# Layer 0 experts: a region of rows per expert, routing in two batches, and another engine for the first split

## The chip, the cores and the metric

One core of a Trainium2 chip. The metric is the time on the device of one execution, in microseconds (us). Times of several runs are told by their median.

## The reference

A two-layer network over two sequences of 1024 rows of 256 numbers. The part that matters here is the feed-forward half of layer 0, a mixture of 8 experts of which each row uses two:

```python
scores = xf @ Wg
ew, ei = jax.lax.top_k(scores, TOP_K)          # TOP_K = 2 of 8 experts
ew = jax.nn.softmax(ew, axis=-1)
cw = jnp.zeros((T, E)).at[jnp.arange(T)[:, None], ei].set(ew)
for e in range(E):
    h = jax.nn.silu(xf @ w1[e]) * (xf @ w3[e])
    y = y + cw[:, e:e + 1] * (h @ w2[e])
```

Ahead of it stand an attention block and a layer norm with scale and shift; behind it comes layer 1, with another attention and four mixture layers. All numbers are float32.

## The kernel before

The kernel is written engine by engine; each engine runs its own list of instructions in order, and semaphores join them. The 2048 rows are 16 tiles of 128 rows, 8 to a sequence ("batch"). Float32 products are made from high and low parts, so every weight is split into a high part (a copy in float32r) and a low part (weight minus high).

The experts of layer 0 go like this. ScalarE normalises the tiles into `HF`, VectorE scales them (`ffn_scale`, recorded as L579), GpSimd shifts them (L583), TensorE transposes them and makes the logits, 8 numbers a row (L1793). VectorE then routes: it finds the two best experts of each row (L1372 to L1388), TensorE counts with a triangle and a matrix of ones how many rows before this one chose the same expert (L1798, L1799), and VectorE sums these counts over the tiles (`PRE`, L1399), adds up how many slots of 128 rows each expert needs (`OF`, L1405), and so has the row of a table in DRAM for each row and choice (`IX`, L1413). The experts' rows lie packed there: 39 slots of 128 rows, so an expert's first row depends on the counts of all rows of both batches.

GpSimd scatters the rows into `slot_in` with 32 indirect DMAs, two for each tile (L810), when the whole of `IX` is there. Ahead of that it has split the low parts of the first expert's three weights (L784) and issued the loads of the second's (L799). Behind it VectorE makes the tables that say which expert a slot uses (to L1437).

The slot loop then runs over 39 slots: SyncE loads the slot's rows into `XT` (L652), TensorE transposes them (L1806), multiplies them by w1 and w3 (recorded as L1613, with all products in high and low parts), and by w2; SyncE stores the result (L662). The load of slot s + 2 stands in SyncE's queue behind the store of slot s - 1. TensorE reads from SBUF, with two register loads a slot and part (`weights_of`, L1811 and L1812), which half of the weight buffer a slot uses. At the end GpSimd gathers each row's two results (L841).

SyncE fills `slot_in` with zeros at the start of the kernel (L624), by DMAs of 256 rows. ScalarE waits for these zeros before it writes the tile that they are copied from, at L978.

Of the kernel before, what the change touches and what calls it, by code (L numbers as in the profile page):

```python
# [5 lines left out]
F32 = mybir.dt.float32  # L6
# [3 lines left out]
I32 = mybir.dt.int32  # L10
ALU = mybir.AluOpType
# [3 lines left out]
P = 128  # L15
# [19 lines left out]
ZEROINGS = SLOTS // 2 + 1  # L35
# [28 lines left out]
def adaln_kernel(nc, x, cT0, wmod0, wqkv0, bqkv0, wo0, bo0, wg, w1, w3, w2,  # L64
                 cT1, wmod1, wqkv1, wo1, gamma, beta, gw1, ew1, consts, out):
    ctx = ExitStack()
    with ctx:
# [11 lines left out]
        slot_in = nc.dram_tensor("slot_in", [SLOTS * SLOT, D], F32, kind="Internal").ap()  # L79
        slot_out = nc.dram_tensor("slot_out", [SLOTS * SLOT, D], F32, kind="Internal").ap()  # L80
# [85 lines left out]
        PF = sb("PF", [P, 2, T], F32, sf)  # L166
        SN = sb("SN", [P, SLOTS + 1], F32, sf)
# [14 lines left out]
        PAD = sb("PAD", [P, 490], F32, sf)  # L182
# [417 lines left out]
        def _(sp):  # L600
# [21 lines left out]
            zrows = slot_in[0:SLOTS // 2 * 2 * P, :].rearrange("(c p r) d -> c p (r d)", p=P, r=2)  # L622
            for c in range(SLOTS // 2):
                sp.dma_start(zrows[c], zero_rows).then_inc(zeroed, 16)  # L624
            sp.dma_start(slot_in[(SLOTS - 1) * P:SLOTS * P, :], zero_rows[:, 0:D]).then_inc(zeroed, 16)
# [24 lines left out]

            def slot_rows(s):
                sp.dma_start(XT[:, s % 2, :], slot_in[s * SLOT:(s + 1) * SLOT, :]).then_inc(xs_load[s % 2], 16)  # L652

            sp.wait_ge(scattered, 16 * 2 * T)
            slot_rows(0)
            slot_rows(1)
            for s in range(SLOTS):
                if s + 2 < SLOTS:
                    sp.wait_ge(xs_tr, s + 1)
                    slot_rows(s + 2)  # L660
                sp.wait_ge(y_evac, s + 1)
                sp.dma_start(slot_out[s * SLOT:(s + 1) * SLOT, :], YO[:, s % 2, :]).then_inc(y_out[s % 2], 16)  # L662
# [35 lines left out]
        def _(pool):  # L698
# [88 lines left out]
            def next_raw(p, n):  # L787
# [8 lines left out]
                w = (w1, w3, w2)[n]  # L796
                src = w[1] if p == 0 else w[bass.ds(expert_at[p + 1], 1), :, :]
                src = src.rearrange("(k p) n -> p k n", p=P) if p == 0 else src.rearrange("a (k p) n -> p (a k) n", p=P)
# [14 lines left out]
            pool.wait_ge(idx_ready, 3)  # L813
            for p in range(1, E0):
# [5 lines left out]
                for n in range(3):  # L820
                    if p >= 2:
# [7 lines left out]
                        pool.wait_ge(wr_next[n], 16 * p)  # L829
# [7 lines left out]
            for t in range(T):  # L837
                if t >= 2:
                    pool.wait_ge(g_used, t - 1)
                for c in range(2):  # L840
                    pool.indirect_dma_start(G0[:, t % 2, c, :], None, slot_out[:, :],  # L841
# [28 lines left out]
        def _(act):  # L870
# [159 lines left out]
            for n in range(3):  # L1030
                act.wait_ge(wr_next[n], 16)
                act.activation(split_weights(n, 1)[0], raw_weights(n), ACT.Copy).then_inc(ws_hi, 1)
# [69 lines left out]
        def _(dve):  # L1102
# [253 lines left out]
            for t in range(T):  # L1356
                ffn_scale(0, t, HF[:, t, :])
            spread(1)
# [9 lines left out]
            dve.tensor_scalar(SN[:, 24:SLOTS + 1], CST[:, C_SLOT:C_SLOT + SLOTS + 1 - 24], 24.0, None, ALU.add)  # L1368
            link(dve.memset(OF[:, :], 0.0))
            modulation_gate(1)  # L1370
            dve.wait_ge(lg_mm, T)
            link(dve.tensor_copy(LG[:, :, 0:E0], PS[:, 6, 0:T * E0].rearrange("p (t e) -> p t e", t=T)))  # L1372
            for t in range(T):
                last = dve.max(T8[:, t, :], LG[:, t, 0:E0])
            link(last)

            dve.tensor_copy(R2[:, :, 0:2], T8[:, :, 0:2])
            dve.tensor_copy(R1[:, :, 0:1], T8[:, :, 0:1])
            link(dve.tensor_tensor(WT[:, 1, :], T8[:, :, 1], T8[:, :, 0], ALU.subtract))
            dve.tensor_copy(WT[:, 1, :], WT[:, 1, :]).then_inc(gate_in, 1)  # L1380
            for t in range(T):
                dve.match_replace(RP[:, t, :], R2[:, t, :], LG[:, t, :], -BIG)
                last = dve.match_replace(RP1[:, t, :], R1[:, t, :], LG[:, t, :], -BIG)
            link(last)
            dve.tensor_tensor(MM[:, :, :], RP[:, :, 0:E0], LG[:, :, 0:E0], ALU.not_equal).then_inc(route_in, 1)
            link(dve.tensor_tensor(A0[:, :, :], RP1[:, :, 0:E0], LG[:, :, 0:E0], ALU.not_equal))
            dve.wait_ge(route_in, 1)
            link(dve.tensor_tensor(A1[:, :, :], MM[:, :, :], A0[:, :, :], ALU.subtract))  # L1388

            dve.wait_ge(gate_exp, 1)  # L1390
            link(dve.tensor_scalar(WT[:, 1, :], WT[:, 0, :], 1.0, None, ALU.add))
            link(dve.reciprocal(W01[:, 0, :], WT[:, 1, :]))
            link(dve.tensor_tensor(W01[:, 1, :], W01[:, 0, :], WT[:, 0, :], ALU.mult))

            dve.wait_ge(route_mm, 1)
            dve.tensor_copy(WIN[:, :, :], PS[:, 7, 0:T * E0].rearrange("p (t e) -> p t e", t=T))
# [611 lines left out]
```

## Time and profile before

| | us |
|---|---|
| median of 3 runs | 2229.58 (2228.79 to 2229.98) |
| profiled execution, its own time | 2228.1 |
| span of its instructions | 2226.7 |
| TensorE busy | 1880.4 (84%) |
| VectorE busy | 1326.3 (60%) |
| ScalarE busy | 671.4 (30%) |
| GpSimd busy | 616.9 (28%) |

The profile is of one execution. Its own time is 1.4 us more than the span, and 1.5 us below the median of the runs. Starts are counted from the span's beginning. Busy shares are of the whole span, and so say little about a stage of 100 us; the rows further down are from that stage.

### The profile page before, as it was taken

Reading aid. Unit: us, or ns where it says so; the run is one execution under the profiler, and the core shown is the slowest. Engines: PE = TensorE matmul, PEld = TensorE weight load, DVE = VectorE, ACT = ScalarE, POOL = GpSimd, SP = SyncE. Lnnn points to the kernel's source line nnn. Section 1 sums busy time; section 2 is a strip of 40 time slices with the busy share of each in tenths; the row PEclk is TensorE's granted clock in tenths of the full one; section 3 lists DMA queues with packets and bytes.
Section 4 is the critical chain, followed back from the end, with each engine's and each line's share of the span. In section 5 each row is a group of like instructions: output and inputs, shape, how many; then the busy total and the mean of one; then the engine's idle time right before and its main releaser. Section 6 shows DMA issues by size and latency. Waiting matters only on the chain.

```text
span 2226.7 us, 30621 instructions
## 1 busy us (share of the span) xinstructions
PE 1880.4 (84%) x9990; PEld 1396.1 (63%) x9990; DVE 1326.3 (60%) x3168; ACT 671.4 (30%) x1215; POOL 616.9 (28%) x928
## 2 busy tenths in 40 slices
PE   4799878997169999961788788699999999999998
PEld 3554465445158899951534544478878877887886
DVE  7776267645523333346655645676676666667667
ACT  2445543564222222224654555310010011001000
POOL 5212351224645545025333433311101001010100
PEclk8889997997579999985899989799999999999999
DMA  4000000001233322121000000100000000000001
GB/s 172 1 3 2 2 1 2 3 3 64 97 98 94 115 82 81 32 81 43 1 1 1 1 1 1 53 20 28 19 20 29 19 19 20 29 19 20 29 9 38
DMA packets 49526, 75.19 MB, mean 34 GB/s; under 512 B 5780, under 2 KB 39318, under 8 KB 49400
## 3 DMA queue, kind: packets, MB, share of 16 engines
q1 hardware_dynamic: 42632, 45.88, 6.4%
q0 software_dynamic: 6768, 27.66, 3.9%
q8 instruction: 75, 1.23, 0.2%
q14 instruction: 51, 0.42, 0.1%
HBM read 56.74 MB, written 16.78 MB: 33 GB/s over the span
## 4 chain that ended last, share of the span: by engine, by line
PE 70%; DVE 15%; ACT 6%; issue 4%; POOL 3%; DMA 1%; DVEq 0%; SPq 0%; POOLq 0%; ACTq 0%
PE PS L1613 46%; PE PS L1743 6%; PE PS L1730 6%; PE PS L1650 4%; DVE MP L1244 3%; ACT PR L969 2%; PE PS L1701 2%; POOL slot_in L810 1%; PE PS L1837 1%; DVE AC L1546 1%; ACT KA L941 1%; PE PS L1624 1%; DMA ON<-slot_out,IX 1%; PE PS L1634 1%; PE PS L1654 1%
## 5 line engine op out<-in xcount | busy, mean ns | idle before, releaser
L1546 DVE SCALAR_TENSOR_TENSOR AC<-PS,WP,AC 128x256 f32<-128x256 f32 x896 | 392.7, 479 | 204.4 <-PE PS L1613 199.2
L1613 PE MATMUL PS<-EH,XH 128*128 128x512 f32 x1024 | 410.3, 401 | 0.3
L1613 PE MATMUL PS<-EH,XL 128*128 128x512 f32 x1024 | 404.8, 395 | 0.0
L1613 PE MATMUL PS<-EL,XH 128*128 128x512 f32 x1024 | 404.6, 395 | 0.0
L969 ACT ACTIVATE PR<-PS 128x1024 f32<-128x1024 f32 (+4 forms) x448 | 269.4, 655 | 233.6 <-PE PS L1730 231.5
L769 POOL TENSOR_SCALAR_AFFINE_SELECT PR<-PR 128x128 f32<-128x128 f32 x512 | 147.2, 292 | 393.4 <-ACT PR L969 321.1
L857 POOL TENSOR_TENSOR EL<-ER,EH 128x1024 fp32r<-128x1024 f32 x32 | 77.3, 2416 | 638.6 <-ACT EH L1066 638.6
L1244 DVE TENSOR_REDUCE MP<-PS 128x1 f32<-128x512 f32 (+3 forms) x384 | 198.1, 552 | 75.1 <-PE PS L1654 50.1
L1613 PEld LDWEIGHTS PS<-EH,XH 128*128 128x128 f32 x1024 | 193.3, 189 | 45.2 <-DVE AC L1546 2.1
L1613 PEld LDWEIGHTS PS<-EH,XL 128*128 128x128 f32 x1024 | 193.2, 189 | 45.0
L1613 PEld LDWEIGHTS PS<-EL,XH 128*128 128x128 f32 x1024 | 193.5, 189 | 41.8
L1066 ACT ACTIVATE EH<-ER 128x1024 fp32r<-128x1024 f32 x32 | 34.0, 1061 | 535.1 <-PE PS L1613 535.1
L1613 PE MATMUL PS<-WB,XTH 128*128 x624 | 183.0, 374 | 2.1 <-DVE XTL L1441 1.1
L1743 PE MATMUL PS<-PR,V 128*17 128x512 f32 (+3 forms) x1536 | 148.8, 490 | 1.5 <-POOL PR L769 1.5
L1730 PE MATMUL PS<-Q,KA 128*128 128x512 f32 (+3 forms) x384 | 131.5, 400 | 16.6 <-DVE PR L1302 10.6
L1730 PE MATMUL PS<-Q,KB 128*128 128x512 f32 (+3 forms) x384 | 128.4, 389 | 15.4 <-ACT PR L969 8.1
L1613 PEld LDWEIGHTS PS<-WB,XTH 128*128 128x128 f32 x624 | 113.9, 189 | 17.5 <-issue 2.7
L1730 PEld LDWEIGHTS PS<-Q,KA 128*128 128x128 f32 x384 | 67.2, 195 | 85.7 <-ACT PR L969 46.4
L1613 PE MATMUL PS<-WB,XTL 128*128 x312 | 114.9, 368 | 0.0
L1613 PE MATMUL PS<-WB,HH 128*128 x546 | 104.6, 292 | 6.7 <-issue 5.1
L1450 DVE TENSOR_TENSOR GG<-PS,SI 128x512 f32<-128x512 f32 x78 | 48.7, 625 | 100.9 <-PE PS L1613 100.9
L1701 PE MATMUL PS<-CST,PR 128*128 128x128 f32 x512 | 83.6, 319 | 23.6 <-POOL PR L757 15.0
(281 smaller groups left out, 3028.7 us busy)
## 6 DMA issues: line engine op xcount, KB each, us to landing
ER<-in_ew SPq DMA_DIRECT2D x64, 256.0 KB, 2.8
R<-in_w POOLq DMA_DIRECT2D x14, 896.0 KB, 5.1
RW<-in_w POOLq DMA_DIRECT2D x7, 896.0 KB, 5.7
XT<-slot_in SPq DMA_DIRECT2D x39, 128.0 KB, 2.2
slot_out<-YO SPq DMA_DIRECT2D x39, 128.0 KB, 1.7
slot_in<-OT SPq DMA_DIRECT2D x19, 256.0 KB, 7.3
X<-in_x SPq DMA_DIRECT2D x1, 2048.0 KB, 11.5
out_x<-OUT_T SPq DMA_DIRECT2D x16, 128.0 KB, 1.7
```

The lines of the kernel that those rows point to most:

```text
L769: pool.affine_select(out=diag, in_=diag, compare_op=ALU.is_ge, fill=0.0, base=0, pattern=[[1, P]], channel_multiplier=-1).then_inc(p_mask. ...
L857: pool.tensor_tensor(EL[:, par, :, :, :], ER[:, par, :, :, :], EH[:, par, :, :, :].bitcast(F32), ALU.subtract).then_inc(er_lo, 1)
L969: act.activation(PR[:, k % 2, j, k * P:S], src, ACT.Exp if L == 0 else ACT.Square, scale=1.0 if L else 0.25).then_inc(p_act.sem, 1)
L1066: act.activation(EH[:, par, :, :, :], ER[:, par, :, :, :], ACT.Copy).then_inc(er_hi, 1)
L1244: dve.tensor_reduce(MP[:, j, i, c:c + 1], PS[:, bank[key], 0:w], AX_X, ALU.max).then_inc(max_red.sem, 1)
L1450: dve.tensor_tensor(GG[:, c0:c0 + w], PS[:, 2 * h + 1, 0:w], SI[:, c0:c0 + w], ALU.mult).then_inc(up_gate, 1)
L1546: dve.scalar_tensor_tensor(out=acc, in0=PS[:, 2 + t % 4, e * D:(e + 1) * D], scalar=weights[:, t, e:e + 1], in1=acc, op0=ALU.mult, op1=ALU ...
L1613: ins = pe.matmul(out_, a, w, start=first and n == 0, stop=last and n == len(pairs) - 1, skip_group_check=True)
L1650: ins = pe.matmul(PS[:, to, 0:w], Q[:, pair, i * P:(i + 1) * P], keys[:, pair, c0:c0 + w], start=True, stop=not last, skip_group_check=True)
L1701: ins = pe.transpose(PS[:, 6 + h, a * P:(a + 1) * P], src[t % 2][:, 2 * pair:2 * pair + 2, :].rearrange("p h c -> p (h c)"), ident)
L1730: ins = pe.matmul(PS[:, to, lo - 512 * c:512], keys[:, pair, k * P:(k + 1) * P], Q[:, pair, lo:hi], start=True, stop=True)
L1743: ins = pe.matmul(PS[32 * j:32 * j + HD + 1, 4 + c, lo - 512 * c:512], V[:, k, 4 * g + j, :], PR[:, k % 2, j, lo:hi], start=k == 0, stop=k ...
```

## The change

Each expert gets a region of 2048 rows of its own in one table `slot_mem`, with 1024 rows behind the last region for slots that hold nothing. A row's place no longer depends on other experts' counts, so the two batches are routed and scattered one by one. The slot loop now has to look up where each slot's rows begin (`RWI`): SyncE reads it into a register before each load and each store. The table is 17408 rows and not 4992, and so 68 DMAs of zeros instead of 20. VectorE makes the first expert's low parts at the end of its routing, and SyncE loads the second expert's weights behind them. VectorE's set-up of the routing tables moves ahead of the scales; `spread`, `modulation_gate` and the gates' weights move behind the routing.

```diff
-ZEROINGS = SLOTS // 2 + 1
+REGION = T * P
+SLOT_ROWS = E0 * REGION + 1024
+ZEROINGS = SLOT_ROWS // 256
...
+            for n, w in enumerate((w1, w3, w2)):
+                sp.wait_ge(ws_lo, n + 1)
+                sp.dma_start(raw_weights(n).rearrange("p (k n) -> p k n", k=HC if n == 2 else KC),
+                             w[1].rearrange("(k p) n -> p k n", p=P)).then_inc(wr_load[n], 16)
+
+            def slot_at(s):
+                return sp.value_load(RWI[0:1, s:s + 1], min_val=0, max_val=SLOT_ROWS - SLOT)
+
             def slot_rows(s):
-                sp.dma_start(XT[:, s % 2, :], slot_in[s * SLOT:(s + 1) * SLOT, :]).then_inc(xs_load[s % 2], 16)
-
+                sp.dma_start(XT[:, s % 2, :], slot_mem[bass.ds(slot_at(s), SLOT), :]).then_inc(xs_load[s % 2], 16)
+
+            sp.wait_ge(idx_ready, 4)
             sp.wait_ge(scattered, 16 * 2 * T)
             slot_rows(0)
             slot_rows(1)
...
+                row = slot_at(s)
                 sp.wait_ge(y_evac, s + 1)
-                sp.dma_start(slot_out[s * SLOT:(s + 1) * SLOT, :], YO[:, s % 2, :]).then_inc(y_out[s % 2], 16)
+                sp.dma_start(slot_mem[bass.ds(row, SLOT), :], YO[:, s % 2, :]).then_inc(y_out[s % 2], 16)
...
             ffn_shifts(0, lambda t: HF[:, t, :])
-            for n in range(3):
-                low_weights_of(0, n)
-                next_raw(0, n)
-            pool.wait_ge(idx_ready, 1)
             pool.wait_ge(zeroed, 16 * ZEROINGS)
             for t in range(T):
+                pool.wait_ge(idx_ready, t // TB + 1)
                 for c in range(2):
-                    pool.indirect_dma_start(slot_in[:, :], bass.IndirectOffsetOnAxis(ap=IX[:, c, t:t + 1], axis=0),
+                    pool.indirect_dma_start(slot_mem[:, :], bass.IndirectOffsetOnAxis(ap=IX[:, c, t:t + 1], axis=0),
                                             HF[:, t, :], None).then_inc(scattered, 16)
...
+            def place(b):
+
+                half = slice(b * TB, (b + 1) * TB)
+                dve.wait_ge(route_mm, b + 1)
+                dve.tensor_tensor(WIN[:, half, :], PS[:, 6 + b, 64:64 + TB * E0].rearrange("p (t e) -> p t e", t=TB),
+                                  EB[:, None, :].to_broadcast([P, TB, E0]), ALU.add)
+                link(dve.tensor_copy(TOT[:, half, :], PS[:, 6 + b, 128:128 + TB * E0].rearrange("p (t e) -> p t e", t=TB)))
+                for t in range(b * TB, (b + 1) * TB):
+                    link(dve.tensor_tensor(PRE[:, t + 1, :], PRE[:, t, :], TOT[:, t, :], ALU.add))
...
+            for n in range(3):
+                dve.wait_ge(ws_hi, n + 1)
+                hi, lo = split_weights(n, 0)
+                dve.tensor_tensor(lo, raw_weights(n), hi.bitcast(F32), ALU.subtract).then_inc(ws_lo, 1)
...
+            for b in range(B):
+                pe.wait_ge(route_in, b + 1)
+                half = slice(b * TB * E0, (b + 1) * TB * E0)
+                pe.matmul(PS[:, 6 + b, 64:64 + TB * E0], CST[:, C_TRI:C_TRI + P], chosen[:, half], start=True, stop=True)
```

How the lists of instructions move, at three places.

VectorE between the scales (`HF`) and the first index table (`IX`), before (the 32 rows `MATCH_REPLACE` left out):

```order
L579 TENSOR_TENSOR HF<-HF,MOD 128x256 x16
L1120 COPY CB<-CS 128x512
L1359 MEMSET LG 128x256
...
L1380 COPY WT<-WT 128x16
...
L1391 TENSOR_SCALAR WT<-WT 128x16
...
L1399 TENSOR_TENSOR PRE<-PRE,TOT 128x8 x16
...
L1412 TENSOR_REDUCE PF<-PA 128x32
L1413 CAST IX<-PF 128x32
```

And in the changed kernel, where `IX` of the first batch is followed by the same 17 rows for the second:

```order
L1375 TENSOR_SCALAR EB<-CST 128x8
L584 TENSOR_TENSOR HF<-HF,MOD 128x256 x16
L1378 MEMSET OF 128x9
L1384 COPY LG<-PS 128x8x8
...
L1409 TENSOR_TENSOR PRE<-PRE,TOT 128x8 x8
...
L1413 TENSOR_REDUCE PF<-PA 128x2x8
L1414 CAST IX<-PF 128x2x8
L1384 COPY LG<-PS 128x8x8
```

The set-up now stands ahead of the scales, the gates' weights (`WT`) are gone from the way to `IX`, and the sum over tiles (`PRE`) has 8 steps on that way and not 16.

GpSimd from the shifts to the second expert's first weight, before:

```order
L583 TENSOR_TENSOR HF<-HF,MOD 128x256 x16
L784 TENSOR_TENSOR WB<-R,WB 128x1792
L799 DMA R<-in_w 128x2x896
L784 TENSOR_TENSOR WB<-R,WB 128x1792
L799 DMA R<-in_w 128x2x896
L784 TENSOR_TENSOR WB<-RW,WB 128x1792
L799 DMA RW<-in_w 128x7x256
L810 DMA slot_in<-HF,IX 4992x256 x32
L816 TENSOR_LOAD LII
```

And now:

```order
L588 TENSOR_TENSOR HF<-HF,MOD 128x256 x16
L819 DMA slot_mem<-HF,IX 17408x256 x32
L825 TENSOR_LOAD LII
L825 ISA x2
L798 TENSOR_TENSOR WB<-R,WB 128x1792
```

The three splits and the three loads ahead of the scatters are gone from GpSimd's list.

SyncE in the slot loop, one store and the load behind it, before:

```order
L662 DMA slot_out<-YO 128x256
L652 DMA XT<-slot_in 128x256
L662 DMA slot_out<-YO 128x256
L652 DMA XT<-slot_in 128x256
```

And now:

```order
L676 DMA slot_mem<-YO 128x256
L661 TENSOR_LOAD RWI
L661 ISA x2
L664 ISA
L664 DMA XT<-slot_mem 128x256
L661 TENSOR_LOAD RWI
L661 ISA x2
```

A register load stands between a store and the load of rows behind it; the one for the next store stands behind that load.

## Rows read from the trace of the kernel before

**Rows 1.** The page's first line.

```profile
span 2226.7 us, 30621 instructions
```

**Rows 2.** Chain that ended last, 555 to 650 us: start, length, what.

```profile
by line: POOL slot_in L810 31.1%; PE PS L1613 16.0%; issue 13.0%; DVE WT L1391 4.9%; PE PS L1793 4.6%; DVE R L1377 3.1%; DVE PRE L1399 3.0%; PE PS L1634 2.7%; DMA slot_in<-HF,IX 2.5%; DVE RP L1383 2.4%; DVE RP L1382 2.4%; DMA XT<-slot_in 2.
...
560.35 1.52 PE PS L1793 x8
...
625.37 2.41 DMA slot_in<-HF,IX
627.79 2.13 DMA XT<-slot_in
```

**Rows 3.** Timeline of GpSimd, 518 to 640 us: start, length, instruction, idle before.

```profile
562.44 3.97 POOL L784 TENSOR_TENSOR WB<-R,WB 128x1792 fp32r<-128x1792 f32 x1 [5.67 <-ACT WB L1004]
...
585.67 1.12 POOL L810 DMA_INDIRECT slot_in<-HF,IX  x1 [7.07 <-DVE IX L1413]
587.10 1.00 POOL L810 DMA_INDIRECT slot_in<-HF,IX  x1 [0.30 <-issue]
...
625.37 0.97 POOL L810 DMA_INDIRECT slot_in<-HF,IX  x1 [0.30 <-issue]
```

**Rows 4.** Timeline of VectorE, 540 to 592 us.

```profile
555.43 0.43 DVE L579 TENSOR_TENSOR HF<-HF,MOD 128x256 f32<-128x256 f32 x1 [0.67 <-ACT HF L892]
...
556.19 0.27 DVE L1359 MEMSET LG<- 128x256 f32 x1
...
557.26 0.42 DVE L1140 TENSOR_SCALAR GT<-PS 128x256 f32<-128x256 f32 x1
...
563.51 2.93 DVE L1377 COPY R<-T 128x32 f32<-128x32 f32 x1
...
571.46 0.41 DVE L1385 TENSOR_TENSOR MM<-RP,LG 128x128 f32<-128x128 f32 x1
...
572.43 4.66 DVE L1391 TENSOR_SCALAR WT<-WT 128x16 f32<-128x16 f32 x1
...
577.62 0.29 DVE L1396 COPY WIN<-PS 128x128 f32<-128x128 f32 x1
...
578.15 3.18 DVE L1399 TENSOR_TENSOR PRE<-PRE,TOT 128x8 f32<-128x8 f32 x16
...
583.56 0.29 DVE L1407 TENSOR_TENSOR POS<-WIN,PRE 128x128 f32<-128x128 f32 x1
...
585.19 0.18 DVE L1413 CAST IX<-PF 128x32 uint32<-128x32 f32 x1
...
591.06 0.17 DVE L1437 CAST LII<-LIF 128x16 int32<-128x16 f32 x1
```

**Rows 5.** Timeline of TensorE, the two routing products.

```profile
571.92 0.80 PE L1798 MATMUL PS<-MM,CST 128*128 128x128 f32 x2 [10.06 <-DVE MM L1385]
572.51 0.64 PE L1799 MATMUL PS<-MM,CST 128*128 128x128 f32 x2
```

**Rows 6.** Timelines of GpSimd and VectorE at the gathers, about 1018 us.

```profile
1017.74 1.02 POOL L841 DMA_INDIRECT ON<-slot_out,IX  x1 [0.30 <-issue]
1019.06 2.17 POOL L841 DMA_INDIRECT ON<-slot_out,IX  x1 [0.30 <-issue]
...
1018.65 1.76 DVE L1167 TENSOR_TENSOR WL<-PR,WH 128x1536 fp32r<-128x1536 f32 x1
```

**Rows 7.** Register loads of `weights_of`; the chain at 761 us; the load of rows issued at 756.16 us.

```profile
L1811 PEldq TENSOR_LOAD <-PAR x78: 296/303/493, 630.1 to 968.2; - x78
...
761.22 1.03 issue
...
DMA to landing us min/median/max: 4.4/4.4/4.4
```

**Rows 8.** The zeroing DMAs of L624, and SyncE's next DMA.

```profile
10.18 15.26 SPq L624 DMA_DIRECT2D slot_in<-OT  x19
...
119.64 0.51 SPq L634 DMA_DIRECT2D max_rows<-MT  x1
```

More of the change, by code:

```diff
@@ L621, in _ @@
             sp.wait_ge(zero_t, 1)
-            zrows = slot_in[0:SLOTS // 2 * 2 * P, :].rearrange("(c p r) d -> c p (r d)", p=P, r=2)
-            for c in range(SLOTS // 2):
+            zrows = slot_mem.rearrange("(c p r) d -> c p (r d)", p=P, r=2)
+            for c in range(ZEROINGS):
                 sp.dma_start(zrows[c], zero_rows).then_inc(zeroed, 16)
-            sp.dma_start(slot_in[(SLOTS - 1) * P:SLOTS * P, :], zero_rows[:, 0:D]).then_inc(zeroed, 16)
             for b in range(B):
@@ L1355, in _ @@
             modulation_rows(1)
-            for t in range(T):
-                ffn_scale(0, t, HF[:, t, :])
-            spread(1)
             dve.memset(LG[:, :, :], BIG)
@@ L1368, in _ @@
             dve.tensor_scalar(SN[:, 24:SLOTS + 1], CST[:, C_SLOT:C_SLOT + SLOTS + 1 - 24], 24.0, None, ALU.add)
+            dve.tensor_scalar(EB[:, :], CST[:, C_SLOT:C_SLOT + E0], float(REGION), None, ALU.mult)
+            for t in range(T):
+                ffn_scale(0, t, HF[:, t, :])
             link(dve.memset(OF[:, :], 0.0))
-            modulation_gate(1)
-            dve.wait_ge(lg_mm, T)
-            link(dve.tensor_copy(LG[:, :, 0:E0], PS[:, 6, 0:T * E0].rearrange("p (t e) -> p t e", t=T)))
@@ L1373, in _ @@
[L1373 to L1392, printed above, removed]
@@ L1393, in _, with choose @@
-            link(dve.tensor_tensor(W01[:, 1, :], W01[:, 0, :], WT[:, 0, :], ALU.mult))
-            dve.wait_ge(route_mm, 1)
-            dve.tensor_copy(WIN[:, :, :], PS[:, 7, 0:T * E0].rearrange("p (t e) -> p t e", t=T))
-            link(dve.tensor_copy(TOT[:, :, :], PS[:, 7, P:P + T * E0].rearrange("p (t e) -> p t e", t=T)))
-            for t in range(T):
-                link(dve.tensor_tensor(PRE[:, t + 1, :], PRE[:, t, :], TOT[:, t, :], ALU.add))
+            def choose(b):
+                dve.wait_ge(lg_mm, (b + 1) * TB)
+                half = slice(b * TB, (b + 1) * TB)
+                link(dve.tensor_copy(LG[:, half, 0:E0], PS[:, 6 + b, 0:TB * E0].rearrange("p (t e) -> p t e", t=TB)))
+                for t in range(b * TB, (b + 1) * TB):
+                    last = dve.max(T8[:, t, :], LG[:, t, 0:E0])
+                link(last)
+                dve.tensor_copy(R2[:, half, 0:2], T8[:, half, 0:2])
+                link(dve.tensor_copy(R1[:, half, 0:1], T8[:, half, 0:1]))
+                for t in range(b * TB, (b + 1) * TB):
+                    last = dve.match_replace(RP[:, t, :], R2[:, t, :], LG[:, t, :], -BIG)
+                link(last)
+                dve.tensor_tensor(MM[:, half, :], RP[:, half, 0:E0], LG[:, half, 0:E0], ALU.not_equal).then_inc(route_in, 1)
+                for t in range(b * TB, (b + 1) * TB):
+                    last = dve.match_replace(RP1[:, t, :], R1[:, t, :], LG[:, t, :], -BIG)
+                link(last)
+                link(dve.tensor_tensor(A0[:, half, :], RP1[:, half, 0:E0], LG[:, half, 0:E0], ALU.not_equal))
+                dve.wait_ge(route_in, b + 1)
+                link(dve.tensor_tensor(A1[:, half, :], MM[:, half, :], A0[:, half, :], ALU.subtract))
@@ new lines, in place @@
+            def place(b):
+                half = slice(b * TB, (b + 1) * TB)
+                dve.wait_ge(route_mm, b + 1)
+                dve.tensor_tensor(WIN[:, half, :], PS[:, 6 + b, 64:64 + TB * E0].rearrange("p (t e) -> p t e", t=TB),
+                                  EB[:, None, :].to_broadcast([P, TB, E0]), ALU.add)
+                link(dve.tensor_copy(TOT[:, half, :], PS[:, 6 + b, 128:128 + TB * E0].rearrange("p (t e) -> p t e", t=TB)))
+                for t in range(b * TB, (b + 1) * TB):
+                    link(dve.tensor_tensor(PRE[:, t + 1, :], PRE[:, t, :], TOT[:, t, :], ALU.add))
+                link(dve.tensor_tensor(POS[:, half, :], WIN[:, half, :], PRE[:, half, :], ALU.add))
+                dve.tensor_tensor(PA[:, 0, half, :], POS[:, half, :], A0[:, half, :], ALU.mult)
+                link(dve.tensor_tensor(PA[:, 1, half, :], POS[:, half, :], A1[:, half, :], ALU.mult))
+                link(dve.tensor_reduce(PF[:, :, half], PA[:, :, half, :], AX_X, ALU.add))
+                dve.tensor_copy(IX[:, :, half], PF[:, :, half]).then_inc(idx_ready, 1)
@@ L1401, in _ @@
+            for b in range(B):
+                choose(b)
+                place(b)
             link(dve.tensor_tensor(CMP[:, :, :], PRE[:, T, :, None].to_broadcast([P, E0, 16]),
```

57 lines of the change are left out of this document (35 added, 22 removed).

## The prediction

> **What bounds the kernel now.** The page's span [rows 1] is 1.4 us short of the execution's own time. TensorE is busy for 84% of it, but that share says nothing about the stage that the change touches, so I read the chain that ended last between 555 and 650 us [rows 2]. The reader is to see that this stage belongs to GpSimd's scatters (31% of the stretch) and to VectorE's routing, and that TensorE, whose last logits end at 561.9, stands idle until the last scatter has landed (625.37 + 2.41) and a slot's rows have been loaded (2.13). The scatters come one after the other on GpSimd [rows 3]: 32 of them, the first at 585.67, the last at 625.37, so 1.28 us each. They wait for the whole index table, which VectorE ends at 585.37 [rows 4]. So whatever starts the scatters earlier, by as much as it does, starts the slot loop earlier, unless something slows the scatters or takes over as the last wait. Behind the first slot TensorE sets the pace, 39 slots without a pause but for a few gaps (below), and all later work follows in order; a gain at this place is kept.
>
> **Term 1, the start of the scatters.** Four parts give the new start.
>
> The set-up of tables, which ran behind the scales from 556.19 to 557.26 [rows 4], now runs ahead of them, with one more small operation: 1.1 us. The scales, shifts, transposes and logits hang on each other, so the last logits end 1.1 us later, at 563.0 and not 561.9.
>
> VectorE begins the first batch's choice behind its sixteenth scale, at 555.86 + 1.1 = 557.0 [rows 4]. It needs 2.8 us to the mask `MM`: that is half of the tiles and half of the match instructions of what took from 562.0 to 571.9, without the stall below. It is done at 559.8, so it is hidden under the logits: TensorE has all sixteen tiles of logits in its queue ahead of the first batch's routing products.
>
> The products took from 571.92 to 573.15 [rows 5]; at half the width I leave them at 1.2 us, so they end at 564.2.
>
> Then `place`: the reads of the counts 0.53 (577.62 to 578.15), 8 of the 16 sums 1.6 (half of 3.2), the positions to `IX` and to the first scatter 2.1 less 0.3 for an operation that falls away (583.56 to 585.67) [rows 3, 4]. That is 3.9 us at the old widths, and the first scatter starts at 568.1. Before it was 585.67: **17.6 us earlier**.
>
> In that number lies the end of a stall. A copy of 32 elements at 563.51 took 2.93 us, and a scalar operation on 16 at 572.43 took 4.66 [rows 4]; the first ended with GpSimd's split of 562.44 to 566.41 [rows 3], and the second I put down to the third of the three splits. With the splits gone from GpSimd both stalls, 2.8 and 4.5 us, go, and the `WT` work leaves the path as well.
>
> The second batch's indices are ready 8.2 us after the first's (choice 4.6, `place` 3.6), at 576; the 17th scatter is due 16 x 1.28 = 20.5 us after the first, at 588.6. So that part hides, with 12 us to spare.
>
> **Term 2, the scatters beside VectorE.** Before, VectorE was done with its tables at 591.2 [rows 4], and most scatters ran alone. Now it works beside them from 568 to about 597. The first scatters, beside small operations, took 1.12 and 1.00 us where the later ones took 0.97 [rows 3]. I put 1.0 us on the 20-odd scatters beside small operations (bounds: 0.2, all that these rows lost, and 2.9, all at the worst of 0.15 for 19).
>
> The three splits are larger. By the one such subtraction in the trace (1536 elements, 1.76 us) [rows 6] each takes 1.76 x 1792 / 1536 = 2.05 us, 6.2 in all, near 587 to 593. They stand beside scatters and not ahead of them. In [rows 6] a gather issued 0.4 us into that subtraction took 2.17 us and not 1.02: held to the end of the subtraction, and then as long as ever. Taken so, a scatter that falls into the first split loses 1.4 us on average, and one in each of the next two 0.8: **+3.0**. The bounds are 0, as GpSimd's instructions may pass, and 6.2, when none passes. I take 3.0, as [rows 6] are the nearest case. The Trainium skill, "SBUF — State Buffer", section "Who interferes with whom", says that a VectorE instruction with two inputs in SBUF holds up only a GpSimd instruction that reads SBUF, and infers that descriptor generation, which needs the write interface, is not stalled by it; by that this term would be 0 and the sum 3 us lower, and the gather of [rows 6] speaks against it.
>
> **Term 3, the register load.** SyncE must read the row's number before each load of rows. TensorE's own such reads take 0.30 us [rows 7], and two of them with what belongs to them showed as a gap of 1.03; I take 0.6 a read (0.3 to 1.0). Ahead of the first slot it stands on the path, behind the last scatter: **+0.6**. In the loop it stands between a store and the next load. There a load of 4.4 us left TensorE a gap of 1.03 [rows 7], so 3.4 us are hidden, and the usual 2.1 to 2.3 leave 1.1 for a read of 0.6: nothing. But 7 of the 39 loads took 3.8 to 5.2 us, each with a gap of 0.27 to 1.6 behind it, as they ran beside an expert's weight loads; they would pay 0.6 each, 4.2 in all, and three loads of about 3 us a little. A load that waits for the weights ahead of it lands no later for starting later, so the bounds are 0 and 4.7; I take **+3.0**. The read for the store stands behind the load, where SyncE waits for the slot's end anyhow.
>
> **What costs nothing, and its cover.** 48 more DMAs of zeros: 19 took 15.3 us to issue [rows 8], so 68 take 55 and end near 72; the next DMA of that queue is due at 119.64 [rows 8], and ScalarE waits for the zeros only behind its first attention group. The cover is some 48 us; were it gone, each further us would delay the maxima's rows. The second expert's weights are now asked for behind VectorE's splits, near 589 to 593, with loads that land by 605; ScalarE copies them behind the moved `gate_in`, by 607; GpSimd takes them up behind its last scatter, near 612. If this cover of 5 us were gone, the first expert's slots would still stand ahead. GpSimd's own queue from that scatter on is the same as before, shifted with the slots.
>
> **The sum.** -17.6 + 1.0 + 3.0 + 0.6 + 3.0 = -10.0. Against the profiled execution's own time, 2228.1, that is 2218.1; this execution lies 1.5 us under the median of the runs, so the forecast for the median is 2229.6 - 10.0 = **2219.6 us**. Its own range, with the bounds of terms 2 and 3 not all at one end, is 2215 to 2225. Less than 0.2% (4.5 us) is about what a measurement of this kernel can't tell from no change.
>
> **Rivals.**
>
> *The splits let the scatters pass.* For it: one gather alone shows the hold, and it might have had another cause. Then 2219.6 - 3.0 = 2216.6, and with the loop's reads hidden too, 2213.6. The inference cited in term 2 is this case.
>
> *VectorE's stream takes the scatters' time (slower).* The mechanism is the hold of [rows 6], for any operation: from 568 to 597 VectorE has work back to back, and 22 scatters fall into it. At 1.0 us each that is 22 us in place of the 4.0 of term 2, so 2219.6 + 18 = 2237.6, slower by 8. The point from which it decides is (10.0 + 4.0) / 22 = 0.64 us a scatter. Against it: the scatters beside the old tail of small operations lost 0.15 and 0.03 [rows 3], and apart from the splits the new stream is of such operations. The same skill page and section speak for it: copies, casts and scalar operations of VectorE can take the ports shared with GpSimd for the whole instruction, and its section "SBUF: two separate sides" says that descriptors then can't be written.
>
> *SyncE's reads become the loop's last wait (no change).* The hidden part is 1.1 to 1.2 us; each 0.1 us above it costs 3.7 over 37 loads. At 1.5 us a read the gain would be gone: 2229 to 2231. Against it: 0.30 for the load itself, never over 0.49 in 78 cases [rows 7].
>
> *The batches don't come apart.* If scatters started only when both batches were placed, the start would be 576 and the sum 8 us worse: 2227.6. For it: the first batch's products already stand behind the last logits. Against it: GpSimd waits for the first half alone.
>
> **Chances.** Forecast 0.56; splits pass 0.24; VectorE's stream 0.06; reads in the loop 0.05; batches together 0.04; else 0.05, half of it slower. The range 2212 to 2227 holds the first two with their bounds, and leaves out about 2 in 10. Faster by over 0.2%: 0.86 (the first two, and what of the others keeps a part of the gain); within 0.2%: 0.08; slower: 0.06.
>
> **What would show it.** In the changed profile: the first scatter at 567 to 569; no VectorE copy of over 1 us between 555 and 570; three VectorE subtractions of 2.05 us, with scatters of about 2 us beside them and 0.97 to 1.1 elsewhere; the last scatter near 612; a read of about 0.6 ahead of the first load of rows; gaps in the loop at the loads beside weights, 0.3 to 0.6 longer than before; zeros done before 80. I am wrong if the first scatter starts after 572, if the scatters take over 46 us in all, if gaps show up in every slot, or if another wait than the scatters ends last ahead of the first slot.

## The result and the profile after

The changed kernel takes 2220.99 us (median of 10 runs, 2213.33 to 2224.95), the kernel before 2228.83 us beside it (10 runs, 2227.19 to 2230.24). The ratio is 0.9964, with a 95% interval of 0.9955 to 0.9974: 8.0 us less, 5.8 to 10.0. The forecast was 2219.6, and 10.0 less. The profiled execution of the changed kernel took 2218.85 us, its span is 2217.2 [rows 1], so 9.5 us less span.

The rows below are from GpSimd's timeline after: start, length, instruction, idle time before it and what ended that. They answer to [rows 3].

```profile
542.69 1.78 POOL L588 TENSOR_TENSOR HF<-HF,MOD 128x256 f32<-128x256 f32 x1 [6.04 <-DVE HF L584]
...
569.18 1.20 POOL L819 DMA_INDIRECT slot_mem<-HF,IX  x1 [10.34 <-DVE IX L1414]
...
586.18 0.97 POOL L819 DMA_INDIRECT slot_mem<-HF,IX  x1 [0.30 <-issue]
587.46 1.78 POOL L819 DMA_INDIRECT slot_mem<-HF,IX  x1 [0.30 <-issue]
589.54 1.63 POOL L819 DMA_INDIRECT slot_mem<-HF,IX  x1 [0.30 <-issue]
591.48 1.64 POOL L819 DMA_INDIRECT slot_mem<-HF,IX  x1 [0.31 <-issue]
593.41 0.97 POOL L819 DMA_INDIRECT slot_mem<-HF,IX  x1 [0.30 <-issue]
...
611.42 0.97 POOL L819 DMA_INDIRECT slot_mem<-HF,IX  x1 [0.30 <-issue]
```

VectorE's timeline after, which answers to [rows 4]:

```profile
540.58 0.41 DVE L1142 TENSOR_SCALAR MOD<-PS 128x256 f32<-128x256 f32 x1
...
542.13 1.76 DVE L584 TENSOR_TENSOR HF<-HF,MOD 128x256 f32<-128x256 f32 x5
...
559.04 0.17 DVE L1388 COPY R<-T 128x16 f32<-128x16 f32 x1
...
565.10 0.23 DVE L1405 TENSOR_TENSOR WIN<-PS,EB 128x64 f32<-128x64 f32 x1 [2.59 <-PE PS L1838]
...
565.49 1.57 DVE L1409 TENSOR_TENSOR PRE<-PRE,TOT 128x8 f32<-128x8 f32 x8
...
568.07 0.17 DVE L1414 CAST IX<-PF 128x16 uint32<-128x16 f32 x1
...
586.38 3.95 DVE L1462 TENSOR_TENSOR WB<-R,WB 128x1792 fp32r<-128x1792 f32 x2
590.25 2.02 DVE L1462 TENSOR_TENSOR WB<-RW,WB 128x1792 fp32r<-128x1792 f32 x1
```

The first scatter starts at 569.18 and no longer at 585.67. The copy at L1388, which had been the stalled one of 2.93 us [rows 4], takes 0.17. Two splits end at 590.33 and the third at 592.27. The three scatters beside them take 1.63 to 1.78 us, and a scatter that had begun 0.2 us ahead of the first split (586.18) takes 0.97: each of the three ends some 0.85 us behind the end of a split, as if most of its work began only then. Such a delay is called a hold below.

The chain that ended last, after, at the first load of rows and at a long load in the loop (start, length, what). It answers to [rows 2] and [rows 7].

```profile
611.42 2.41 DMA slot_mem<-HF,IX
...
613.90 0.48 SPq L661
...
614.41 0.18 SPq L661
...
614.89 2.09 DMA XT<-slot_mem
```

```profile
742.97 0.04 SPq L676
...
743.53 0.26 SPq L661
...
743.82 0.15 SPq L661
...
744.24 4.39 DMA XT<-slot_mem
...
749.11 1.07 issue
```

The reads of a row's number are the pieces of L661, between the landing of the last scatter and the load, and again between a store (L676) and a load, here one of 4.39 us that leaves TensorE a gap of 1.07. TensorE's timeline shows two such gaps, at slots 25 and 30 (counted from 0), where the kernel before has none:

```profile
837.65 0.51 PE L1650 MATMUL PS<-WB,HH 128*128 x2 [1.07 <-issue]
...
880.99 0.59 PE L1650 MATMUL PS<-WB,HH 128*128 x2 [1.08 <-issue]
```

SyncE's timeline shows that the zeros, 68 DMAs in place of the 19 of [rows 8], are issued long before its next DMA:

```profile
10.19 49.88 SPq L629 DMA_DIRECT2D slot_mem<-OT  x68
118.19 0.51 SPq L638 DMA_DIRECT2D max_rows<-MT  x1
```

**One starting point for all runs.** The part ahead of this stage differs by up to 2.9 us between profiled executions of kernels that share it, the slot loop by up to 5.0. So the table counts from the end of the last modulation row on VectorE (540.58 + 0.41 in the changed kernel, 540.91 before). "Loop" runs from TensorE's first transposes of a slot to VectorE's last copy of a slot's output, "idle" is the loop less TensorE's busy time in it, "rest" what follows up to the end of the span. All of it is in us, from one profiled execution each.

| kernel | first scatter | scatters, first to last | last scatter to first load | first load | loop | idle | rest |
|---|---|---|---|---|---|---|---|
| before | 44.76 | 39.70 | 2.42 | 86.88 | 345.23 | 9.67 | 1251.41 |
| changed | 28.19 | 42.24 | 3.47 | 73.90 | 348.01 | 11.81 | 1252.08 |
| e1_setup_behind | 26.09 | 42.20 | 3.46 | 71.75 | 346.49 | 10.94 | 1252.24 |
| e2_reads_ahead | 28.19 | 42.21 | 2.58 | 72.98 | 342.55 | 9.13 | 1249.74 |
| e3_low_zeroed | 28.19 | 40.07 | 3.46 | 71.72 | 351.08 | 12.24 | 1251.21 |
| e4_before_reads | 44.29 | 39.65 | 3.49 | 87.43 | 343.23 | 8.86 | 1252.97 |
| e5_splits_in_pieces | 28.20 | 40.54 | 3.47 | 72.21 | 350.09 | 12.64 | 1251.19 |
| e6_earlier_still | 22.62 | 40.38 | 2.59 | 65.59 | 345.30 | 9.58 | 1252.64 |
| e7_before_vector_splits | 37.56 | 42.03 | 2.42 | 82.01 | 343.21 | 8.95 | 1252.94 |
| e8_before_zeros | 44.79 | 39.70 | 2.43 | 86.92 | 342.65 | 8.38 | 1251.65 |
| e9_gpsimd_splits | 38.59 | 39.93 | 3.48 | 82.00 | 347.84 | 11.67 | 1254.83 |
| e10_wait_apart | 21.98 | 40.54 | 2.59 | 65.11 | 347.55 | 10.36 | 1251.21 |

Up to the first load a stage that was not edited comes out within 0.2 us, most within 0.1, but for e4_before_reads, whose indices were ready 0.5 earlier; the loop and the rest do not. So the causes are read from the left half, and the times of whole runs serve for the sum.

### The profile page after: what moved, and what is told of

Read it like the earlier page. It is cut to its first block, busy times and chain, and to the rows that moved or that the text cites. A ratio compares the mean times of both kernels' runs of the same rounds, so it can differ in the third digit from the quotient of the medians.

```text
span 2217.2 us, 31090 instructions
## 1 busy us (share of the span) xinstructions
PE 1881.3 (85%) x9994; PEld 1393.4 (63%) x9994; DVE 1326.5 (60%) x3190; ACT 671.5 (30%) x1215; POOL 607.0 (27%) x922
## 4 chain that ended last, share of the span: by engine, by line
PE 71%; DVE 14%; ACT 6%; issue 4%; POOL 3%; DMA 2%; SPq 0%; DVEq 0%; POOLq 0%; ACTq 0%
PE PS L1650 47%; PE PS L1780 6%; PE PS L1767 6%; PE PS L1687 4%; DVE MP L1253 3%; ACT PR L978 2%; PE PS L1738 2%; POOL slot_mem L819 1%; PE PS L1877 1%; DVE AC L1583 1%; ACT KA L950 1%; PE PS L1661 1%; DMA ON<-slot_mem,IX 1%; PE PS L1671 1%; PE PS L1691 1%
```

## The experiments

The expectations were on record before each run. Ratios are to the kernel before, beside the same runs.

**Where the gain comes from: e7_before_vector_splits and e9_gpsimd_splits.** Between them they part the moved splits from all the rest. In e7 the kernel before gets only the moved splits, and with them SyncE's loads of the second expert; first GpSimd's part of the edit, then VectorE's behind its tables:

```diff
-            for n in range(3):
-                low_weights_of(0, n)
-                next_raw(0, n)
             pool.wait_ge(idx_ready, 1)
...
+            for n in range(3):
+                dve.wait_ge(ws_hi, n + 1)
+                hi, lo = split_weights(n, 0)
+                dve.tensor_tensor(lo, raw_weights(n), hi.bitcast(F32), ALU.subtract).then_inc(ws_lo, 1)
...
```

> The kernel before with one part of the change alone: the first expert's three splits go from GpSimd to VectorE, behind the tables, and SyncE asks for the second expert; no regions, one routing of all 16 tiles. Theory (the two stalls of VectorE, 2.8 us at a copy and 4.5 us at a scalar operation, come from GpSimd's splits): both go, the first scatter comes 7.3 us earlier against the start of the stage (44.76 us behind the last modulation row before, now 37.5), the splits hold three scatters as in the changed kernel (+2.2), the first load of rows 5 us earlier, total near 2223, ratio 0.9977. Rival (the stalls come from elsewhere, so the batches bring the whole gain): first scatter at 44.8 us behind that row, holds of 2.2 on top, total 2229 to 2231.

Measured: 2225.05 us (9 runs), ratio 0.9983 [0.9973, 0.9993]. VectorE's timeline of e7 at the operations that [rows 4] show stalled, then GpSimd's first scatter:

```profile
565.10 0.18 DVE L1377 COPY R<-T 128x32 f32<-128x32 f32 x1
...
571.15 0.17 DVE L1391 TENSOR_SCALAR WT<-WT 128x16 f32<-128x16 f32 x1
...
579.55 0.18 DVE L1413 CAST IX<-PF 128x32 uint32<-128x32 f32 x1
```

```profile
580.03 1.24 POOL L810 DMA_INDIRECT slot_in<-HF,IX  x1 [21.68 <-DVE IX L1413]
```

Both stalls are gone (0.18 and 0.17, not 2.93 and 4.66), the first scatter is 7.20 us earlier (37.56, not 44.76) and the holds cost 2.33. At the first scatter the theory held to 0.1 us; the whole run is 2 us slower than its 2223. GpSimd's splits had made the stalls: the loads between them, which left GpSimd too, are not in e9 below, and there a stall comes back.

In e9 the changed kernel gives the splits back from VectorE to GpSimd, ahead of the scatters, and keeps all the rest (regions, batches, reads, set-up, `WT` off the path):

```diff
             ffn_shifts(0, lambda t: HF[:, t, :])
+            for n in range(3):
+                low_weights_of(0, n)
...
```

> The changed kernel with one part taken back: the first expert's three splits are GpSimd's again, ahead of its scatters; regions and the two batches stay, and SyncE still asks for the second expert. Counted from the end of the last modulation row, the first scatter came at 44.8 us in the kernel before, 37.6 with the splits alone moved to VectorE, 28.2 in the changed kernel. Theory (the batches can gain nothing that GpSimd's queue ahead of the scatters does not let them): the first scatter follows the last split, which starts when ScalarE's copies are there (21.5) and takes 3 x 4, so 34 to 36, whenever the first batch is placed; no scatter is held (span 40.1); first load of rows near 78.5 (86.9 before, 73.9 changed), total 8 less than before ahead of the slots and some 2 back in the loop: near 2223, ratio 0.9973. Rival (VectorE is stalled by the splits again, and its tables stay the wait): first scatter at 38 or later, some us behind the last split, total 2225 or more.

Measured: 2227.55 us (12 runs), ratio 0.9995 [0.9986, 1.0004]. The theory fell and the rival held. GpSimd's and VectorE's timelines of e9:

```profile
565.64 7.89 POOL L798 TENSOR_TENSOR WB<-R,WB 128x1792 fp32r<-128x1792 f32 x2 [5.78 <-ACT WB L1019]
573.50 3.95 POOL L798 TENSOR_TENSOR WB<-RW,WB 128x1792 fp32r<-128x1792 f32 x1
580.60 1.20 POOL L825 DMA_INDIRECT slot_mem<-HF,IX  x1 [3.16 <-DVE IX L1420]
```

```profile
566.51 11.96 DVE L1415 TENSOR_TENSOR PRE<-PRE,TOT 128x8 f32<-128x8 f32 x8
...
579.48 0.17 DVE L1420 CAST IX<-PF 128x16 uint32<-128x16 f32 x1
```

The splits ended at 577.45, and the scatters didn't follow them: eight additions of 8 elements, 1.57 us in the changed kernel, took 11.96 and ended 1.0 us behind the last split. The first three of them end 0.02 to 0.03 us behind the end of a split each, the other five take 0.17 each. The Trainium skill, "SBUF — State Buffer", section "Who interferes with whom", says that a VectorE instruction with two inputs in SBUF contends with a GpSimd instruction that reads SBUF, and that whichever came first blocks the other; these additions agree.

So the rest of the change without the moved splits gave nothing that the measurement can tell (about 1 us by the ratio's middle, against 4.9 us at the first load; in its profiled execution the loop and the rest ran 2.6 and 3.4 longer), the moved splits alone about 4, both together 8. At the first scatter the halves alone are worth 6.2 and 7.2 us, and together 16.6: batches help only as far as VectorE is free to place the first one.

**The set-up: e1_setup_behind.** The changed kernel with its eleven set-up operations back behind the scales:

```diff
+            for t in range(T):
+                ffn_scale(0, t, HF[:, t, :])
             dve.memset(LG[:, :, :], BIG)
...
-            for t in range(T):
-                ffn_scale(0, t, HF[:, t, :])
```

> The changed kernel with the eleven set-up operations put back behind the scales. My theory: ahead of the scales they cost 2.2 us and not 1.1, since five normalised tiles wait for VectorE when it is done with them, and five scales in a row hold up GpSimd's first shift. Then the last logits end near 562 and not 564.0, the first scatter starts at 566.5 to 567.5 and not 569.2, the scales and shifts alternate as in the kernel before, and the time is 2.0 us below that of the changed kernel (2219 against its 2221). The rival: the set-up costs its own 1.1 us alone, and GpSimd's late first shift has another cause; then the first scatter moves by 1.1. If the choice of the first batch needs the set-up's time (it starts 1.1 us later behind the scales), nothing is gained: first scatter at 569.

Measured: 2215.58 us (6 runs), ratio 0.9942 [0.993, 0.9955]. The first scatter came at 26.09, 2.10 us earlier. GpSimd's first shift in e1:

```profile
543.43 0.77 POOL L588 TENSOR_TENSOR HF<-HF,MOD 128x256 f32<-128x256 f32 x1 [4.95 <-DVE HF L584]
```

It takes 0.77, and 1.78 in the changed kernel. There ScalarE had five tiles ready by the time the set-up ended, and VectorE ran five scales back to back (542.13, 1.76 us); GpSimd's first shift stood behind them. So the set-up cost its own 1.1 us and 1.0 us of a hold. By the ratios the whole run is 4.9 us below the changed kernel; the part beyond 2.1 is not explained (the loop of its one profile was 1.5 shorter).

**The splits beside the scatters: e3_low_zeroed and e5_splits_in_pieces.** In e3 VectorE fills the first expert's low parts with zeros, so their share of the product is left out:

```diff
-                dve.tensor_tensor(lo, raw_weights(n), hi.bitcast(F32), ALU.subtract).then_inc(ws_lo, 1)
+                dve.memset(lo.bitcast(F32), 0.0).then_inc(ws_lo, 1)
```

> The changed kernel in which VectorE fills the first expert's low parts with zeros in place of the three subtractions (the low parts of that expert's weights are left out of the result; order, waits and the time at which the second expert's weights are loaded stay within a microsecond). My theory: the subtractions, with both inputs in SBUF, hold up three scatters, 1.78, 1.63 and 1.64 us against 0.97. With a fill, which reads nothing, all three take 0.97 to 1.1, the last scatter starts 2.0 us earlier against the first, and the time is 2 us lower (2219). Rival 1: any long operation of VectorE holds them, or its writes do: then they stay near 1.6. Rival 2: the weight loads that SyncE starts there slow them: then they stay slow too, at the same places relative to those loads.

Measured: 2216.33 us (5 runs), ratio 0.9947 [0.9934, 0.996]. A fill and the scatter beside it, from VectorE's and GpSimd's timelines of e3:

```profile
589.52 1.55 DVE L1462 MEMSET WB<- 128x1792 f32 x1 [0.32 <-issue]
```

```profile
589.60 0.97 POOL L819 DMA_INDIRECT slot_mem<-HF,IX  x1 [0.30 <-issue]
```

All scatters beside fills take 0.97, and the 32 run in 40.07 us, 2.17 less. A fill of 1.55 us writes as many elements and reads none, and the weights' loads that SyncE starts there stayed. So neither a long operation of VectorE, nor its writing, nor these loads hold a scatter; what is left is the subtraction's reading. In e5 each subtraction is cut into seven:

```diff
+                for c in range(0, 2 * HID, 256):
+                    ins = dve.tensor_tensor(lo[:, c:c + 256], raw_weights(n)[:, c:c + 256], ...
```

> The changed kernel with each of VectorE's three splits cut into seven subtractions of 256 columns. Theory (a scatter is held to the end of the one VectorE instruction that reads two SBUF tensors, and then runs as ever): a piece takes about 0.35 us (the five back-to-back scales of that shape in the changed kernel), so a scatter beside pieces loses 0 to 0.35 and takes 1.0 to 1.35; none takes 1.6 or more. The 32 scatters run from first to last in about 41.2 us (42.24 with whole splits, 40.07 with fills), so about 1 us less time than the changed kernel at the first load of rows. Rival (what counts is the stretch in which VectorE reads, whatever its instructions): scatters of 1.6 to 1.8 stay, 42.2 us or more, no gain or a loss, as 21 pieces take 7.4 us and not 6.2. Total: 1 us is within what the comparison can show, so the scatters' rows decide.

Measured: 2218.36 us (6 runs), ratio 0.9955 [0.994, 0.9971]. GpSimd's and VectorE's timelines of e5:

```profile
588.53 1.18 POOL L819 DMA_INDIRECT slot_mem<-HF,IX  x1 [0.30 <-issue]
590.02 1.04 POOL L819 DMA_INDIRECT slot_mem<-HF,IX  x1 [0.30 <-issue]
```

```profile
587.45 4.78 DVE L1463 TENSOR_TENSOR WB<-R,WB 128x256 fp32r<-128x256 f32 x14
592.14 2.43 DVE L1463 TENSOR_TENSOR WB<-RW,WB 128x256 fp32r<-128x256 f32 x7
```

The scatters take 1.03 to 1.18, the 32 run in 40.54 us: 1.70 less than with whole splits, against about 1 expected, for 1.2 us more of VectorE's time, which nobody waits for. So a scatter is let in between two instructions. By the ratios e5 is 2.0 us below the changed kernel, but their intervals overlap, and its profiled execution is not below it (its loop took 2.1 longer).

**The register reads: e2_reads_ahead and e4_before_reads.** In e2 SyncE reads each row's number ahead of the wait that it used to follow:

```diff
+            first, second, ahead = slot_at(0), slot_at(1), slot_at(2)
             sp.wait_ge(scattered, 16 * 2 * T)
-            slot_rows(0)
-            slot_rows(1)
+            slot_rows(0, first)
+            slot_rows(1, second)
...
                 row = slot_at(s)
+                if s + 3 < SLOTS:
+                    ahead = slot_at(s + 3)
                 sp.wait_ge(y_evac, s + 1)
```

> The changed kernel with SyncE's register reads moved ahead of the waits (the read for slot s + 3 stands before the wait for the result of slot s), so that no read stands between a wait and a load of rows. My theory: the reads cost 1.0 us ahead of the first slot and about 3 us in the loop, where they delay seven or so loads that run beside an expert's weights. Then a store and the next load of rows stand 0.4 us apart and not 1.1, the loop takes 347 us as before the change and not 350, and the time is 3 to 4 us below that of the changed kernel (2217). Rival: a load beside weights lands when the weights are through, however early it starts, or rows in eight regions 2 MB apart are slower to load; then only the first 1.0 us is won (2220), and the gaps in the loop stay.

Measured: 2211.94 us (5 runs), ratio 0.9938 [0.9926, 0.9951]. From the last scatter to the first load 2.58, 0.89 less. Store to load in the loop, SyncE's timelines of the changed kernel and of e2:

```profile
636.51 0.37 SPq L676 DMA_DIRECT2D slot_mem<-YO  x1
637.65 0.35 SPq L664 DMA_DIRECT2D XT<-slot_mem  x1
```

```profile
635.25 0.37 SPq L679 DMA_DIRECT2D slot_mem<-YO  x1
635.80 0.34 SPq L664 DMA_DIRECT2D XT<-slot_mem  x1
```

1.14 us became 0.55 (0.36 in the kernel before); TensorE's idle time in the loop fell from 11.81 to 9.13, so the rival, by which the gaps stay, does not hold. The loop's other 2.8 us are TensorE's busy time, 336.2 and 333.4 us for the same matmuls, which the edit does not touch. In e4 the kernel before gets the reads, from a table that holds its own rows:

```diff
+            def slot_at(s):
+                return sp.value_load(RWI[0:1, s:s + 1], min_val=0, max_val=(SLOTS - 1) * SLOT)
...
-                sp.dma_start(XT[:, s % 2, :], slot_in[s * SLOT:(s + 1) * SLOT, :]).then_inc(xs_load[s % 2], 16)
+                sp.dma_start(XT[:, s % 2, :], slot_in[bass.ds(slot_at(s), SLOT), :]).then_inc(xs_load[s % 2], 16)
```

> The kernel before, with one part of the change alone: SyncE reads the row of each slot from a table into a register before each load and store of the slot loop (the rows stay packed). My theory: + 1.0 us ahead of the first slot and about + 3 in the loop, so 2232 to 2233 against 2229, with the gaps of the loop longer at the loads beside weights. If the wider scatter of the changed kernel's times (2213 to 2225, against 2227 to 2230 before) comes from the reads, this kernel shows it too. Rival: the loop's loss comes from the regions in DRAM and not from the reads: then only + 1.0, 2230, and times within 3 us of each other.

Measured: 2230.37 us (11 runs), ratio 1.0016 [1.0007, 1.0024]. The read ahead of the first slot costs 1.07 us (3.49 less 2.42), as in the changed kernel (1.05). In the loop its profiled run shows no cost: 8.86 us idle against 9.67. The loads that run beside weights landed sooner by about what they started later (2.9 to 4.5 us where they had taken 4.2 to 5.2). But this execution was the fastest of the 11, and by the ratio the reads cost 3.6 us in all (1.6 to 5.3), against 4 by the theory and 1.0 by the rival; so the run does not exclude a cost in the loop. Its times spread over 6.2 us, those of the kernel before beside it over 7.3, so the reads don't show as the cause of the changed kernel's wider spread (11.6).

**The zeros: e8_before_zeros.** The kernel before with `ZEROINGS = 68` and a table of 17408 rows.

> The kernel before with another part alone: a table of 17408 rows and 68 zeroing DMAs instead of 20 at the start. Theory (SyncE's queue is free till the first maxima's rows near 119): zeros issued by 61 us, first maxima's rows at 118 to 120, last modulation row at 540 to 542, total unchanged, ratio 0.999 to 1.001. Rival (the extra 12.6 MB written to HBM, or the wider table, slows the attention stage or the slots): ratio over 1.001.

Measured: 2228.11 us (11 runs), ratio 0.9998 [0.9989, 1.0007], the first scatter at 44.79: nothing, as forecast.

**Put together: e6_earlier_still and e10_wait_apart.** e6 takes e1, e2 and e5, and lets VectorE choose for the first batch between its scales; TensorE's products for that batch (`counts(0)`) move into the loop over tiles, and ScalarE normalises six tiles ahead and not four:

```diff
+            for t in range(10):
+                ffn_scale(0, t, HF[:, t, :])
             dve.memset(LG[:, :, :], BIG)
...
+            for t in range(10, 13):
+                ffn_scale(0, t, HF[:, t, :])
...
                 choose(b)
+                if b == 0:
+                    for t in range(13, T):
+                        ffn_scale(0, t, HF[:, t, :])
                 place(b)
...
+                if s == 12:
+                    counts(0)
...
-            for t in range(T + 4):
+            for t in range(T + 6):
```

> The changed kernel with what the runs so far point to, put together: the set-up behind scale 10 (VectorE waits there anyway), SyncE's register reads ahead of its waits, splits in pieces, ScalarE two normalised tiles further ahead, and the first batch's choice behind scale 13, its routing products inside the logits loop. Counted from the end of the last modulation row on VectorE, the first scatter came 28.19 us later in the changed kernel and 26.09 with the set-up behind. Theory (VectorE's stream between the first batch's last logits and its positions sets the start): logits of tile 8 end near 12 us from that row, then choice 4.6, three scales 1.1 to 2.2, sums and positions 3.6, start of the scatter 0.9: 22 to 23.5, so 5 to 6 us earlier than in the changed kernel; with the reads 0.9 ahead of the first slot and about 2.5 in the loop and 1 at the splits, 9 to 11 less than the changed kernel's profiled 2218.9: 2208 to 2210, ratio to the kernel before near 0.991. Rival 1 (TensorE's pace sets it: products inside the loop wait and hold the transposes): last logits 1.1 or more later, first scatter near 26, total near 2212. Rival 2 (the second batch becomes the wait): a pause ahead of the 17th scatter, which eats the gain.

Measured: 2209.82 us (5 runs), ratio 0.9916 [0.9904, 0.9929]; the first scatter at 22.62, no pause ahead of the 17th. The theory held. What was left over in it, 0.94 us between the indices and the first scatter in every kernel with regions, and 0.30 in every one without, is the question of e10, which takes e6 and gives GpSimd's waits the order of the kernel before:

```diff
+            pool.wait_ge(idx_ready, 1)
             pool.wait_ge(zeroed, 16 * ZEROINGS)
             for t in range(T):
-                pool.wait_ge(idx_ready, t // TB + 1)
+                if t == TB:
+                    pool.wait_ge(idx_ready, 2)
```

> The kernel of e6_earlier_still with GpSimd's waits ahead of the first scatter in the order of the kernel before: for the indices first, for the zeros behind. In every kernel with regions the first scatter started 0.94 us behind the end of the indices, in every kernel without them 0.30, with GpSimd idle in both. Theory (the wait that ends last is put on the scatter itself in the one order and on an instruction ahead of it in the other, and the scatter needs 0.64 us more from its own wait on): 0.30 us, all that follows 0.64 earlier, total 0.6 less than e6, within what the comparison can show. Rival (the longer table or the half-width indices cost it): 0.94 stays.

Measured: 2207.88 us (4 runs), ratio 0.9904 [0.989, 0.9918], the lowest of this study: 20.5 us less than the kernel before beside it. VectorE's and GpSimd's timelines of e10:

```profile
562.61 0.17 DVE L1421 CAST IX<-PF 128x16 uint32<-128x16 f32 x1
```

```profile
563.09 1.20 POOL L824 DMA_INDIRECT slot_mem<-HF,IX  x1 [2.72 <-DVE IX L1421]
```

From 562.78 to 563.09 are 0.31 us. At the first scatter the order of two waits was worth 0.64 us, which the times of whole runs can't tell; that it lies in which instruction carries the last wait is only argued.

## Why the prediction came out as it did

Ahead of the first slot the mechanism held, with three terms mis-sized in both directions. In the loop the sum came near by other gaps than those forecast, which was luck, and so was that the errors all but cancel. Forecast -10.0; the two spans differ by 9.5, of which the table gives -16.57 + 2.54 + 1.05 at the stage, +2.78 in the loop, +0.67 in the rest, on which the forecast put nothing and which differs as much between kernels that share it. The medians differ by 8.0.

- **Term 1**, -17.6, was -16.57. "The last logits end 1.1 us later": 2.1 later (they end at 564.04, 23.05 behind the modulation row, and 20.96 before). The step counted the set-up's own time and missed that tiles would pile up behind it and be scaled in one burst, in which GpSimd's first shift was held; e1 showed the 2.1. The products ended 0.96 behind the last logits (1.2 forecast). `place` was 3.24 to the end of the indices (565.00 to 568.24), but the first scatter followed 0.94 behind and not 0.30: 4.18 of 3.9 in all; e10 showed the 0.64 to be the order of GpSimd's waits.
- The end of the stalls, in Term 1, was put down to GpSimd's splits from their ends alone. e7 and e9 showed it: 7.20 us of 7.3 when they go, and a stall of 10 us in a new place when they come back.
- **Term 2**, +4.0, was +2.54. The splits took 3.0 in the forecast and 2.14 in the trace (0.81 + 0.66 + 0.67): it counted a hold for a scatter at any point of a split, while over the first half of the first split (586.38 to 587.46) the scatter begun ahead of it was still under way, or the 0.30 us of issue behind that. The rival by which the splits let scatters pass is refuted by those three rows, and e3 and e5 show the hold to last to the end of the one instruction that reads. The Trainium skill, "SBUF — State Buffer", section "Who interferes with whom", says that a VectorE instruction with two inputs in SBUF contends with a GpSimd instruction that reads SBUF, and infers that descriptor generation, which needs the write interface, is not stalled by it. The held scatters (1.63 to 1.78 us, against 0.97 beside fills) have an SBUF table, `IX`, among what they read, so they may fall under the first statement, and no run here tests the second by itself: the forecast's reading of the two, by which this term would be 0, left `IX` out. The small operations, 1.0 in the forecast, cost 0.4: only two of the later scatters took over 1.05 (1.13 and 1.09).
- **Term 3** ahead of the first slot, +0.6, was +1.05: the forecast took the read at twice TensorE's 0.30, but on SyncE it is two pieces, 0.48 and 0.18, and the load's own steps behind them. In the loop, +3.0 was forecast; the loop was 2.78 longer, 2.1 of that idle time. With regions and reads in place the idle time is 10.9 to 12.6 us in five kernels, with the reads ahead 9.1 to 10.4 in three, without reads 8.4 to 9.7 in three: about 2 to 3 us. The forecast let the seven late loads of the kernel before pay 0.6 each. In the changed kernel the gaps at slots 7 and 15 grew by 0.5 and 0.6 us and the one at slot 24 stayed, but those at 11, 12, 19 and 32 shrank by 1.8 in all, and new ones of 0.70, 1.07 and 1.08 came at 10, 25 and 30. All five kernels with regions and late reads have gaps at these three slots, and none of the four without regions does, though e4 has the late reads (8.9 idle). So the reads alone don't make them; why they come with the regions stays open, and where each load falls beside the weights' loads differs between the kernels.
- **Costs nothing**: the zeros (e8), and the later start of the second expert, whose loads were issued at 588 to 592 and whose high parts ScalarE had ended at 602.7, ahead of GpSimd's take-up at 612.41.
- The rivals with VectorE's stream (22 us on the scatters) and with batches that don't come apart were both far off: 2.54, and a first scatter at 569.18. Nor did SyncE's reads become the last wait of every slot: the loop of 39 slots lost 2.78 us.

## What to carry to other kernels

Ask of every pair of engines that share a path what each does to the other while it runs: here two edits that were each worth 0 to 4 us gave 8 together, since one engine's long instructions had stalled the other. When something moves ahead of a pipeline, count what piles up behind it and comes out in one burst. And compare stages from a common event: a stage repeated to 0.2 us where whole executions of one kernel differed by several.

## What was not expected of the hardware

- Two-input subtractions of VectorE hold a GpSimd scatter to their end (1.63 to 1.78 us, not 0.97); cut to 256 columns each they cost it 0.06 to 0.21.
- GpSimd's splits held eight tiny additions of VectorE from 1.57 to 11.96 us; five back-to-back scales of VectorE held one shift of GpSimd from 0.77 to 1.78.
- A register read and a load by its value put 1.05 us on SyncE's path ahead of a load, and 1.14 in place of 0.36 between a store and a load; with the read made earlier the second is 0.55.
- Two waits in the other order started a scatter 0.64 us sooner.
